# Three edges instead of two per stationary column of a TensorE gather, in a graph network kernel

**Profiler page.** One profiled execution on the slowest core, in us unless ns is written; L12 is line 12 of the kernel. 1 busy time (PEld: TensorE's weight loads), 2 busy tenths in 40 slices (PEclk: granted clock), 3 DMA queues, 4 the chain that ended last, 5 costly groups with the idle time before them and its releaser, 6 DMA issues.

```text
span 2678.5 us, 59128 instructions
## 1 busy us (share of the span) xinstructions
PE 2166.2 (81%) x21135; PEld 1868.1 (70%) x21135; DVE 1901.9 (71%) x6907; ACT 839.4 (31%) x2462; POOL 1813.7 (68%) x1766
## 2 busy tenths in 40 slices
PE   6799279996998898688888688988679995599971
PEld 6788149996577786367776367776359995499971
DVE  9999745887367777477777667777546777457776
ACT  1122131121321221322212222212345666346663
POOL 6877737777477666577667677667556667677773
PEclk9899659999899998699999889999769998599995
DMA  8999818996178888378888368888246776368861
GB/s 285 322 345 391 243 29 291 377 352 244 48 246 283 286 303 278 86 234 275 299 277 300 108 229 271 305 278 300 84 105 212 266 252 201 94 223 258 260 219 41
DMA packets 299539, 635.94 MB, mean 237 GB/s; under 512 B 106923, under 2 KB 130677, under 8 KB 275780
## 3 DMA queue, kind: packets, MB, share of 16 engines
q1 hardware_dynamic: 223584, 545.67, 57.5%
q0 software_dynamic: 56160, 56.36, 9.8%
q10 hardware_dynamic: 19588, 31.50, 3.3%
HBM read 450.51 MB, written 182.82 MB: 236 GB/s over the span
## 4 chain that ended last, share of the span: by engine, by line
DVE 31%; PE 27%; ACT 14%; DMA 10%; issue 9%; POOL 6%; ACTq 1%; SPq 1%; DVEq 0%; POOLq 0%
PE ps L1844 16%; ACT big L843 7%; DVE ringG L1278 7%; PE ps L1802 4%; DMA edge_side<-q_at_start 4%; ACT ringG L872 4%; DVE ringG L1398 3%; DVE edge_side L1278 3%; PE ps L1872 3%; POOL ringG L755 3%; DMA ef_mix<-edge_side 2%; DVE ringG L1258 2%; POOL nodes L755 2%; PE ps L1811 2%; DVE ringG L1250 2%
## 5 line engine op out<-in xcount | busy, mean ns | idle before, releaser
L1844 PE MATMUL ps<-big 128*128 128x192 f16 (+1 forms) x17929 | 1626.8, 251 | 26.0 <-DMA big<-kept 20.0
L755 POOL DMA_INDIRECT ringG<-tab,src_i x1234 | 1255.3, 1017 | 540.6 <-issue 354.3
L1844 PEld LDWEIGHTS ps<-big 128*128 128x128 fp8e5 x17929 | 1541.8, 99 | 68.2 <-issue 39.1
L1278 DVE SCALAR_TENSOR_TENSOR ringG<-ringG,same 128x64 f32<-128x64 f32 x2075 | 577.6, 278 | 26.1 <-DMA ringG<-tab,src_i 0.9
L1278 DVE SCALAR_TENSOR_TENSOR edge_side<-edge_side,same 128x64 f32<-128x64 f32 x1245 | 345.2, 277 | 109.8 <-DMA edge_side<-q_at_start 105.4
L843 ACT ACTIVATE big<-ps 128x384 int32<-128x384 f32 (+3 forms) x670 | 257.0, 483 | 354.2 <-PE ps L1844 354.2
L861 ACT ACTIVATE ringG<-ringG 128x512 f32<-128x512 f32 x156 | 98.2, 630 | 716.2 <-DVE ringG L1358 712.2
L755 POOL DMA_INDIRECT ringG<-in_x,src_i x216 | 247.2, 1144 | 78.2 <-issue 63.1
L1398 DVE SCALAR_TENSOR_TENSOR ringG<-ringG,expo 128x65 f32<-128x65 f32 x830 | 236.6, 285 | 64.1 <-DVE ringG L1398 2.3
L1872 PE MATMUL ps<-edge_side,ident 128*128 128x512 f32 x312 | 179.8, 660 | 121.0 <-DVE edge_side L1278 105.8
L872 ACT ACTIVATE ringG<-ringG,expo 128x65 f32<-128x65 f32 x832 | 210.5, 335 | 0.0
(11 more groups left out here) (284 smaller groups left out, 1820.7 us busy)
## 6 DMA issues: line engine op xcount, KB each, us to landing
big<-kept SPq DMA_DIRECT2D x156, 1152.0 KB
sums<-ringG SPq DMA_DIRECT2D x260, 256.0 KB
big<-kept SPq DMA_DIRECT2D x78, 720.0 KB
big<-kept SPq DMA_DIRECT2D x78, 576.0 KB
edge_side<-ef_mix SPq DMA_DIRECT2D x156, 256.0 KB, 3.2
edge_side<-q_at_start SPq DMA_DIRECT2D x156, 256.0 KB
kept<-big SPq DMA_DIRECT2D x26, 1152.0 KB, 9.0
sums_w<-ringG SPq DMA_DIRECT2D x104, 264.0 KB
```

Of the source, the lines that this page charges most:

```text
L755: return pool.indirect_dma_start(out=out_ap, out_offset=None, in_=table, in_offset=bass.IndirectOffsetOnAxis(ap=index, axis=0))
L1278: return v.scalar_tensor_tensor(now, before if u == 0 else source[:, (u - 1) * D:u * D], same[:, c:c + 1], now, ALU.mult, ALU.add)
L1844: mm = pe.matmul(ps[:, b, 0:2 * n] if wide else ps[:, b, to:to + n], hot[t][:, unit.us[u] * P:(unit.us[u] + 1) * P], opener[:, 0:2 * n] if ...
```

**Old kernel.**

- time, median of 3 runs: 2670.47 us (2667.33 to 2694.43)
- profiled execution: 2680.27 us, span 2678.5 us
- TensorE busy, clock: 2166.2 us (81%), 0.889
- VectorE busy: 1901.9 us (71%)
- GpSimd busy: 1813.7 us (68%)
- ScalarE busy: 839.4 us (31%)
- moved by DMA: 635.94 MB, mean 237 GB/s

**Task.**

```python
def _L0(x, ...):                       # and L1: the same with three products
    agg = segment_sum(x[src], dst)     # pass 0 (L0), pass 1 (L1)
    ...
def _L2(...):                          # passes 2, 3, 4
    for l in range(3):
        cat = concatenate([h[src], h[dst], edge_features])
        m = relu(cat @ msg_W1[l] + msg_b1[l]) @ msg_W2[l] + msg_b2[l]
        agg = segment_sum(m, dst)
        h = gru_cell(agg, h, ...)
def _gat_layer(x, ...):                # L3, twice: passes 5, 6
    h = x @ W
    e = leaky_relu((h @ a_src)[src] + (h @ a_dst)[dst], 0.2)
    w = exp(e - segment_max(e, dst)[dst])
    out = segment_sum((w / segment_sum(w, dst)[dst])[:, None] * h[src], dst)
```

**Modification.** A stationary column now holds three edges, with weights 2^-7, 2^1 and 2^9; the moving operand holds each word as four bytes, cast to f16. A trip has 6 such columns in every pass, so TensorE fetches 18 edge columns and GpSimd 14. The sum times 128 is an int32 whose byte 0 is the first edge's byte, byte 1 the second's, byte 2 the third's. ScalarE evicts each chunk of two columns once and then copies the bytes of each edge, with a stride of 4, straight into the rows; VectorE's shifts and masks go. What stays with it are copies for edges that share a source, now three a chunk. The code tiles are two thirds as long, but there are 13 bit planes instead of 7, and one more step joins bits. In the message passes ScalarE evicts before it clips a trip's last group rather than after, and TensorE's edge products come one group later in its order.

```diff
-FULL = (2, 2, 2, 3)
+FULL = (1, 1, 2, 2)
+EACH = 3
+CHUNKS = UMAX // 2
+COPIES = [(1, 2), (0, 1), (0, 2)]
+GROUPS_OF = [range(0, 2), range(2, 3), range(3, 4)]
...
-PLANES = [range(0, 1), range(1, 3), range(3, 5), range(5, 7)]
+PLANES = [range(0, 2), range(2, 6), range(6, 10), range(10, 13)]
-NPL = 7
-TO_INT, TO_HIGH = 2048.0, 0.5
+UP_EVEN, UP_ODD = 5, 1
+NPL = 13
+TO_INT = 128.0
...
# ScalarE
-                for b in banks:
-                    n = min(2, unit.u - 2 * b)
-                    act.wait_ge(bank_done, BANKS_BEFORE[k] + way.before(i) + b + 1)
-                    of = ps[:, b, 0:n * size].rearrange("p (u k d) -> p u k d", u=n, k=3)
-                    for x, scale in enumerate((TO_INT, TO_HIGH)):
-                        ins = nc.scalar.activation(got[:, x, :, 2 * b:2 * b + n].rearrange("p k u d -> p u k d"), of,
-                                                   ACT.Copy, scale=scale)
-                    ins.then_inc(evicted, 1)
+                for x, m in enumerate(unit.chunks):
+                    us, count = unit.of_chunk(m), CHUNKS_BEFORE[k] + way.before(i) + x + 1
+                    act.wait_ge(chunk_done, count)
+                    act.wait_ge(placed, CHUNKS_BEFORE[k] + way.before(i))
...
+                    nc.scalar.activation(got[:, us[0]:us[-1] + 1], of, ACT.Copy, scale=TO_INT).then_inc(evicted, 1)
+                    js = unit.groups_of(m)
+                    for j in js:
+                        act.wait_ge(slot_open[slot_of(k, g + j)], 16 * stores_before(k, g + j))
...
+                    act.wait_ge(evicted, OPEN + count)
+                    s0, h = slot_of(k, g + js[0]), FULL[js[0]]
+                    for e in range(EACH):
+                        at = unit.start(js[0], e) * n
+                        ins = nc.scalar.activation(
+                            rows[:, s0:s0 + len(js), at:at + h * n].rearrange("p j (h n) -> p (j h) n", h=h) if len(js) == 1 else
+                            rows[:, s0:s0 + len(js), at:at + n],
+                            bytes_of[:, us[0]:us[-1] + 1, e::4], ACT.Copy)
+                    ins.then_inc(placed, 1)
...
                         elif 2 <= k < 5:
+                            if wanted_next(k, g):
+                                evict(k, (g + 1) // GROUPS)
                             clip(k - 2, g)
+                            continue
...
# VectorE: the table's split, the tiles, the copies
-                        ins = split_rows(split[:, t], table[:, t], w)
+                        ins = v.tensor_copy(split[:, t], table[:, t, 0:n])
...
+            def join_bits(q):
+
+                xs = planes[:, PLANES[q].start:PLANES[q].stop]
+                return chain.mark(v.scalar_tensor_tensor(xs, xs, 2, xs, ALU.logical_shift_right, ALU.bitwise_or))
...
-            def take_piece(k, i, s):
+            def twin_piece(k, i, m, x):
...
+                to, of = COPIES[x]
+                taken[0] = chain.mark(v.copy_predicated(
+                    columns(to), twins[:, x, i, us[0]:us[-1] + 1].unsqueeze(2).to_broadcast([P, len(us), w]), columns(of)))
...
# TensorE
-                split, n = split_of(way), 3 * way.width
+                split, n = split_of(way), 4 * way.width
...
                         for q in range(len(TILES)):
                             fetch_piece(k, i, at, turn_of, q, way.most)
-                            edge_products(l, (q + 2) % ERING, (q + 2) % EBANKS, at(16, 16 * (loads + (q + 2) // ERING)),
+                            edge_products(l, (q + 1) % ERING, (q + 1) % EBANKS, at(16, 16 * (loads + (q + 1) // ERING)),
```

More of the change, by code:

```diff
@@ L159, in __init__, with of_chunk, groups_of @@
         self.hot, self.u = hot, sum(hot)
-        self.banks = -(-self.u // 2)
         self.first = next(j for j in range(GROUPS) if hot[j])
-        self.us = [at for j in range(GROUPS) for at in range(self.tile(j), self.tile(j) + hot[j])]
-    def tile(self, j):
-        return sum(FULL[:j + 1]) - self.hot[j]
+        self.us = range(UMAX - self.u, UMAX)
+        self.chunks = [m for m in range(CHUNKS) if any(u in self.us for u in (2 * m, 2 * m + 1))]
+    def of_chunk(self, m):
+        return [u for u in (2 * m, 2 * m + 1) if u in self.us]
+    def groups_of(self, m):
+        return [j for j in GROUPS_OF[m] if self.hot[j]]
     def cold(self, j):
-        return COLS - 2 * self.hot[j]
+        return COLS - EACH * self.hot[j]
     def start(self, j, which):
-        return COLS - self.hot[j] - (0 if which else FULL[j])
+        return COLS - (EACH - which) * FULL[j]
     def cold_columns(self, j):
[L174 to L189, removed]
+        return list(range(self.cold(j)))
     def columns(self, which):
@@ L826, in _, with evict @@
         def _(act):
[L827 to L833, removed]
+            def evict(k, i):
+                way, unit, g = PASSES[k], PASSES[k].unit(i), i * GROUPS
+                n, got, bytes_of = 4 * way.width, parts_of(way).bitcast(I32), parts_of(way).bitcast(U8)
+                rows = ringG[:].bitcast(U8)
+                if i == 0 and 2 <= k < 5:
                     act.wait_ge(q_scattered, 16 * NT * (k - 1))
@@ L884, in store_features, with wanted_next @@
                     act.dma_start(ef_mix_d(k)[:, n * EIGHTH:(n + 1) * EIGHTH], ef_parts[:, x]).then_inc(ef_mix_out, 16)
+            def wanted_next(k, g):
+                return g + 1 < NG and (g + 1) % GROUPS == PASSES[k].unit((g + 1) // GROUPS).first
             def act_pass(k):
-                banks = PASSES[k].banks
                 if k == 1:
@@ L891, in act_pass @@
                     load_features(1)
-                evict(k, 0)
+                if PASSES[k].unit(0).first == 0:
+                    evict(k, 0)
                 for i in range(TRIPS):
@@ L1079, in run_wave @@
                         v.wait_ge(*done(name, c))
[L1081 to L1090, removed]
             def split_table(k, table):
                 way, parts = PASSES[k], len(TILES)
-                w, split = way.width, split_of(way)
+                n, split = 4 * way.width, split_of(way)
                 if k == 2:
-                    v.tensor_copy(opener[:, 0:3 * w], split[:, 0]).then_inc(split_ready, parts)
+                    v.tensor_copy(opener[:, 0:n], split[:, 0]).then_inc(split_ready, parts)
                 else:
@@ L1100, in split_table @@
                         t = slice(t.start, t.stop)
-                        ins = split_rows(split[:, t], table[:, t], w)
-                        if q == 0:
+                        ins = v.tensor_copy(split[:, t], table[:, t, 0:n])
+                        if q == 0 and way.width == D:
                             link(ins)
-                            ins = v.tensor_copy(opener[:, 0:3 * w], split[:, 0])
+                            ins = v.tensor_copy(opener[:, 0:n], split[:, 0])
                         ins.then_inc(split_ready, 1)
@@ L1109, in split_chunk @@
             def split_chunk(c):
-                way, t = PASSES[2], slice(tiles(c).start, tiles(c).stop)
-                return split_rows(split_of(way)[:, t], pq.bitcast(U32)[:, t, 0:D], way.width)
+                t = slice(tiles(c).start, tiles(c).stop)
+                return v.tensor_copy(split_of(PASSES[2])[:, t], pq.bitcast(U8)[:, t, 0:4 * D])
             def make_codes():
-                number, plane, bit0, bit1, of = (stage[m] for m in range(5))
+                number, plane, odd, keep, of = (stage[m] for m in range(5))
@@ L1129, in make_codes @@
+                link(v.tensor_tensor(keep[:, 0], keep[:, 0], keep[:, 2], ALU.mult))
+                v.scalar_tensor_tensor(of[:, 0], of[:, 0], float(BIT_OF[0]), keep[:, 0], ALU.mult, ALU.mult)
+                v.scalar_tensor_tensor(of[:, 1], of[:, 1], float(BIT_OF[1]), keep[:, 1], ALU.mult, ALU.mult)
+                link(v.tensor_scalar(of[:, 2], of[:, 2], float(BIT_OF[2]), None, ALU.mult))
                 for x in range(NPL):
@@ L1140, in make_twins @@
                 by_group = src_i[:].rearrange("p (i j c) -> p i j c", j=GROUPS, c=COLS)
-                for h, js, n in ALL.places():
-                    for x, j in enumerate(js):
-                        at = n + x * h
-                        link(v.tensor_tensor(twins[:, :, at:at + h], by_group[:, :, j, COLS - 2 * h:COLS - h],
-                                             by_group[:, :, j, COLS - h:COLS], ALU.is_equal))
+                for j in range(GROUPS):
+                    h, at = FULL[j], sum(FULL[:j])
+                    for x, (one, other) in enumerate(COPIES):
+                        a, b = ALL.start(j, one), ALL.start(j, other)
+                        ins = v.tensor_tensor(twins[:, x, :, at:at + h], by_group[:, :, j, a:a + h], by_group[:, :, j, b:b + h],
+                                              ALU.is_equal)
+                link(ins)
             def start_piece(i, q):
@@ L1266, in take_products, with columns @@
-            def take_products(k, i):
-                for s in range(TAKE):
```

(79 more changed lines are left out.)

249 lines of the change are left out of this document (101 added, 148 removed).

**Estimate beforehand.** Each pass has its own limit: TensorE, then GpSimd in pass 1, coupled engines in message passes, TensorE in 5 and 6, VectorE in pass 0. Gains of 10, 75, 18, 0 and 12 sum to 115 us: 2560 us, 8 in 10 between 2480 and 2640.

**Effect.** Change in run time: -7.6%.

The changed kernel takes 2472.86 us (median of 4 runs, 2472.06 to 2474.27), the kernel before 2671.39 us in the same comparison: ratio 0.9241, 95% interval 0.9188 to 0.9293.

The account below looks back on a forecast made before the run.

Parts of the forecast that it names:

- the message trip: Message passes: trip falls from 25 us to 23 us, 2 us in 39 trips, about 75 us.
- some waits: Message passes: unsized remainder that, with 17.6 us of hot work and 4 us of edge products, makes a 23 us trip.
- TensorE's own work: Message passes: TensorE's hot work falls little, from 18.4 us to about 17.6 us a trip.
- The rivals for the message passes: Message passes: 14 gathers instead of 16 and fed tiles cut by a third, listed within the 75 us gain.
- Pass 1: TensorE's trip falls from 19.3 to 16.8 us, GpSimd's 18.5 us becomes the limit; 0.7 us in 13 trips, 10 us.
- Passes 5 and 6: TensorE is full at 20.2 us a trip; of its 2.4 us gain 0.7 is kept, in 26 trips 18 us.
- The fear: Passes 5 and 6: nine byte copies replace five second evictions on ScalarE, 3 us more a trip in one block.
- Pass 0: VectorE's pass: joining step and larger planes give back what shorter tiles and dropped shifts save; gain nothing.
- Between the passes: First units and the shorter splits give 2 us in each of six passes, 12 us.
- The way to the other side: Three evictions and nine copies, some 7 us in series, cost every trip 1 us: about 2740 us; slower by over 1% 0.06.

**Why the prediction named the right stages and was too small.**

**The main cause of the gain: in the message passes TensorE no longer waits.** They give 141.6 of the 208 us by which the profiled spans differ. The kernel before had a ring of waits there: ScalarE could evict a trip's sums only after its clip, VectorE stood still for all the evictions (25.0 us in 7 trips), filled the row starts late, and TensorE stood still for those (26.2 us in 8 trips). A trip took 25.7 us on average, and 21.3 us in the changed kernel. Two parts of the change act against that ring. The order alone (evict before the clip, edge products a group later), put into the kernel before, took 88 us off (2684.93 to 2596.56 us), 82.6 us of it in the message passes. With the order put back the changed kernel lost 12 us (2484.93 us), but with the rows also handed over all at once instead of by chunks it took 2622.11 us, with message passes nearly as long as before (303 to 311 us against 311 to 312). That run's wait was harder than the old one (VectorE stood still up to 8.6 us, not 4.6), and the chunks alone were not tried in the kernel before.

**What the order alone leaves open.** With it the message passes of the kernel before took 282.8 to 285.2 us, against 262.1 to 265.8 us in the changed kernel. These 59 us were not taken apart. In the run with the order alone TensorE's remaining idle time, 6.9 us in 200, was put down to the fed tiles, and GpSimd's 16 gathers filled 195.4 of 200 us with their gaps. So shorter tiles and 14 gathers may well have a share in them.

**The step that failed** was the message trip: the prediction added 17.6 us of gathers on TensorE, 4 us of edge products and "some waits" to 23 us. It came to 21.3 us. The waits were put at some 1.4 us and measured 0.1 us: TensorE was busy 198.8 of 200 us. The prediction had read the ring in the rows, and even that the change broke it a group earlier, but it kept a share of it instead of asking who would be full once it was open. The gathers were sized at the pace of a stretch with waits and a lower clock in it: at full pace, in pass 1 with all evictions put ahead of the copies, the same 150 matmuls took 16.7 us (the prediction itself had 16.8 us for them there). Edge products came to 4.4 us (eight in a row take 29 or 30 ns each, the product with the identity 0.86 us). And the old trip, from which 23 us were taken away, was not 25 but 25.7 us on average.

**TensorE's own work did not fall.** The prediction said that it would fall by 0.8 us a trip. But the second trip of each of the first two message passes took 21.30 us in the kernel before as well, and so did several trips with the order alone. Its busy time per trip did fall, from 22.3 to 21.2 us. The granted clock accounts for most of that: it averaged 0.96 over 200 us with the ring in them, 1.00 after, and 4% of 25.7 us are 1.0 us. In the kernel before the clock fell to the lower of its two levels for short stretches after some of TensorE's stalls: it was 1.00 from 1220 to 1260 us, TensorE stood still from 1260.8 to 1264.3 us, and from 1264.9 to 1268.0 us the clock was 0.50.

**The rivals for the message passes.** Two of 16 gathers left out of the kernel before changed nothing (ratio 0.9995). Feeding half as many bytes again in the changed kernel cost its message passes 1.6 to 3.9 us each. Neither opened the ring; the prediction had listed both as parts of the gain, and for the 59 us beyond the order's that stays possible.

**Pass 1: the forecast was near (17.2 us, forecast 10), and its reason half right.** It said that TensorE's work would fall to 16.8 us a trip and that GpSimd's gathers, 18.5 us, would become the limit. TensorE's trips took 18.0 us, 16.7 of them work. Two gathers fewer left the pass at 222.7 us, matmuls of 192 columns at 224.5 us, both together 201.2 us: two limits side by side. TensorE's held a wait of 1.1 us for the third chunk's eviction.

**Passes 5 and 6: right mechanism, too small (40.5 us, forecast 18).** The fear was that ScalarE's nine copies, in one block, would give back most of TensorE's gain. They cost 0.62 us each as assumed, and TensorE's waits for the third chunk were 1.3 us at most; 1.6 us a trip were kept instead of 0.7. With all evictions ahead of the copies in passes 1, 5 and 6 another 11.7 us went (2466.71 against 2478.39 us, same chip).

**Pass 0: forecast no change, measured 16.3 us more with the start.** The joining step and larger planes were named, and set equal to what went. Leaving the joining step out gave 26.5 us of the kernel's time, so VectorE does set this pass. The start alone is 7.9 us longer, the pass 8.4 us.

**Between the passes: 25.0 us less, forecast 12.** This was not taken apart by a run. The prediction named shorter splits and shorter first units.

**The way to the other side** (evictions and copies in series, 1 us lost a trip) did not come in this form. Two runs show that work in series on ScalarE can cost that much: with the old order back, and VectorE waiting for all evictions and copies of a trip, the changed kernel took 149 us more, and with 5 us of comparisons put on ScalarE in pass 0 that pass grew by some 15 us. In the first of them the release of each chunk when it is ready made the difference; alone the old order cost 12 us.

**What to carry to other kernels.**

Where the engines of a stage wait for each other once a trip and none is full (here TensorE was busy 87%, VectorE 75%, GpSimd 84% with its gaps, ScalarE 21%), it can be the ring that sets the pace. Price a change that opens it by the work of the engine that will then be full, with no share of the old waits and at the pace of a full stretch. The trace before may hold such a stretch: here a trip at the start of a message pass, before the ring had closed, took the 21.3 us that nearly all trips took after the change. And to find which part of a change did it, put parts into the old kernel as well as out of the new one: here the order was worth 88 us in one and 12 us in the other, because a second part, the release by chunks, kept TensorE full without it.

An engine with idle time is not free for more work if its results are handed on in order: ScalarE was 42% busy in pass 0, and 5 us more a trip in front of its evictions cost more than they took from the full engine.

**What the runs showed of the hardware.**

TensorE at full pace: with the evictions first, most trips of pass 1 took 16.69 us at clock 1.00 with TensorE always busy. Each is 147 matmuls of 256 columns and 3 of 512, so 256 columns cost 16.69 / 153 = 109.1 ns; from one start to the next the trace has 108 to 110 ns, and 215 to 216 ns for 512 columns. By the Trainium skill ("TensorE: Matmul & The Clock Gate", section "Back-to-back issue gap") 256 columns take 262 cycles of the 2.4 GHz clock, 109.2 ns; the trace agrees. The same section gives lower measured figures for streams with weight loads, 131 ns for 512 columns; here, with a weight load before each matmul, the trace has 215 ns or more, and the measurement decides.

The granted clock and waits of a few us: it was 0.97 and 0.95 in the message pass before, where TensorE stood still about 3.4 us a trip in pieces of up to 4.7 us, and 1.00 in the changed kernel, where it stood still 0.1 us a trip.

A profile can count one matmul as two: the f32 product of 512 columns with the identity matrix stands as two records, about 0.43 us apart, with a weight load each. Who counts trips by records has to count these so.

ScalarE copies 128x512 bytes, read with a stride of 4, in 0.62 us, as long as it takes for 128x512 f32 within SBUF (0.62 us, the clip) and hardly longer than for 128x512 f32 from PSUM (0.58 us): here the elements count, not their bytes.
